# A Mamba layer's convolution of B and C: four taps' products made at once, moved by ScalarE, summed by one product

## The chip, the cores and the metric

One core of one Trainium2 chip runs the whole program in one launch. The metric is the device time of an execution in microseconds (us). TensorE, VectorE, ScalarE, GpSimd and the DMA queues each run a program of their own, in order, and wait for each other through semaphores. TensorE has two clock levels, 1.2 and 2.4 GHz; the profile gives the granted clock as a share of 2.4.

## The reference, cut to what matters

Eight sequences of 512 tokens with 128 features pass through a mixture-of-experts layer, a state-space (Mamba-2) layer and the same mixture-of-experts layer again, each added to its input. The change lies in the second. Its start, from the reference:

```python
zxbcdt = jnp.einsum('bld,ed->ble', u, W_in)
z, xBC, dt = ...          # 128, 128 + 16 + 16, and 8 columns
xBC = conv(xBC, conv_w)   # per channel, 4 taps over time, padded by 3 at the left
xBC = silu(xBC + conv_b)
x, Bm, Cm = ...           # 128, 16 and 16 columns
y = _ssd(x * dt, A * dt, Bm, Cm, chunk=32) + x * Dskip
y = layernorm(concat([y, z])) @ W_out.T
```

B and C have 16 channels each. A convolution over time with 4 taps can be made as four products with the same input, each with the weights of one tap and the input shifted by one token more.

## The kernel before

Channels lie on the 128 partitions and the 512 tokens of a sequence along the row. The normalised input of the layer is kept as two parts, a high one (`m_xh`) and a low one (`m_xl`), each with 3 zero columns ahead of the tokens. A product of full precision is made of three matmuls over 512 columns (`split_mm`, L61): high weights by high input (L64), high by low (L65), low by high (L66).

`conv(out, w, p, done, taps)` (L1587) makes a convolution with such triples, one per tap, all into the same PSUM bank, with the input shifted by the tap's number. For x it is `conv_x` with the weights `wx`, for B and C `conv_bc` with `wbc`. The weights of a tap are W_in's rows scaled by that tap. For B and C, 80 of the 128 output rows are used: C four times (one copy for each chunk of a tile) and B once. `bc_out` on ScalarE (L1182) applies the bias and SiLU to these rows and writes `m_Cc` (64 rows) and `m_Bc` (16 rows).

The layer runs as steps, one per sequence: step 0 is written out among the last instructions of the first mixture-of-experts layer, steps 1 to 6 are a loop (`run_middle`, two steps a turn), and step 7 (`last`) is written out among the first instructions of the next layer. Each engine has a `step(s, p)` in which the order of its work is written by hand. In step s TensorE turns the output of sequence s-1 (`y_turn`, `output`), convolves sequence s, and starts sequence s+1 (`x_turn`, `times`, `sums`). ScalarE copies or applies functions: `m_xh` of s+1 (`x_high`), the two exps, `m_xc` (`x_out`), `m_yT` of s-1 (`y_copy`), `m_xskip` (`x_skip`), `m_Cc` and `m_Bc`, then sixteen small copies that spread `m_xdt` into `m_XB` (`spread_x`), and last the four normalised tiles of sequence s+2 (`norm.scaled`, `mamba_xn`). VectorE makes `m_xl`, the y of s-1, the softplus of the time steps of s+1 as a chain of short operations up to `m_at_own`, then `residual(s - 1)`, `m_xdt`, the decays and the masked products. GpSimd makes the powers and spreads the decays.

Semaphores count sequences: `now(engine, sem, s)` waits for the work of sequence s, `before(engine, sem, s)` for that of s-1. PSUM has eight banks; bank 7 holds the second group of segment sums (`PSEG[1]`) and the turned y (`PYT`), bank 4 the convolution of B and C (`PBC`) among others.

Of the kernel before, what the change touches and what calls it, by code (L numbers as in the profile page):

```python
# [589 lines left out]
def constants():  # L590
# [25 lines left out]
        "own_chunk": row[:, None] // STATE == block,  # L616
        "head_of": row[:, None] // HDIM == np.arange(HEADS)}
# [128 lines left out]
class MambaWeights:  # L746


    def __init__(self, nc, R, ins, ctx):
# [27 lines left out]
        self.tx, self.tbc = tmp("tx", [P, TAPS, D]), tmp("tbc", [P, TAPS, D])  # L777
# [17 lines left out]
    def clear(self, dve):  # L795
        dve.memset(self.rbc[:, :], 0.0).then_inc(self.cleared, 1)
        dve.memset(self.cw_bc[:, :], 0.0).then_inc(self.cleared, 1)
        dve.memset(self.R["cb_bc"][:, :], 0.0).then_inc(self.cleared, 1)
        dve.memset(self.share[:, :], 1.0 / (2 * HALF))

    def sync(self, sp):
# [14 lines left out]

        for r in range(BLOCKS + 1):
            src = C0 if r < BLOCKS else B0
            rows = slice(r * STATE, (r + 1) * STATE)
            loads += [(self.rbc[rows, :], W_in[src:src + STATE, :]),  # L820
                      (self.cw_bc[rows, :], conv_w[src - HALF:src - HALF + STATE, 0, :]),
                      (R["cb_bc"][rows, :], col(conv_b[src - HALF:src - HALF + STATE]))]
# [6 lines left out]
        sp.wait_ge(self.cleared, 3)  # L829
# [5 lines left out]
    def scalar_taps(self, act):  # L835
        act.wait_ge(self.rows_in, self.loads[0])
        act.activation(self.R["after_r"][:, :], self.R["after"], ACT.Copy)
        for t in range(TAPS):
            act.activation(self.tbc[:, t, :], self.rbc[:, :], ACT.Identity, scale=self.cw_bc[:, t:t + 1])
# [16 lines left out]
    def scalar_bc(self, act):  # L856
        act.wait_ge(self.turned, 1)
        act.activation(self.R["wbc_hi"][:, :], self.bc_bank[:, :], ACT.Copy).then_inc(self.high_parts, 1)
# [97 lines left out]
class MambaSignals:  # L956


    def __init__(self, nc, ctx):
        def sems(names):  # L960
# [16 lines left out]
def mamba_stage(nc, R, ctx, signals, norm, loading):  # L977
# [7 lines left out]
    def sems(names):  # L985
# [15 lines left out]
    xc, Cc, Bc = sb("xc", [P, L]), sb("Cc", [NC, L]), sb("Bc", [STATE, L])  # L1001
    xdt, xdec, xskip = sb("xdt", [P, L]), sb("xdec", [P, L]), sb("xskip", [P, L])
# [22 lines left out]
    PYT = bk[7]  # L1025
# [5 lines left out]
     seg0_ready, seg1_ready, y_ready, st_ready, stt_ready, yoff_ready, yt_ready, o_ready) = signals.tensor  # L1031
    (xh_ready, exp_ready, decay_ready, carry_ready, xc_ready, cb_ready, e0_ready, e1_ready, states_copied,
     xb_ready, yT_ready, xskip_ready) = signals.scalar
# [102 lines left out]
    def scalar(act):  # L1136
# [44 lines left out]

        def bc_out(s):  # L1182
# [29 lines left out]
        def step(s, p):  # L1212
# [15 lines left out]
         o.cleared, o.step) = (x_high, dt_exp, decays, carries, states_copy, y_copy, x_out, x_skip, bc_out, exps, spread_x,  # L1228
                               cleared, step)
# [319 lines left out]
    def tensor(pe):  # L1549
# [50 lines left out]
        def segments(s, first):  # L1600
# [5 lines left out]
            if not first:  # L1606

                before(pe, yT_ready, s - 1)
# [105 lines left out]
        def conv_bc(s, p, taps=range(TAPS)):  # L1714
            conv(PBC[:, :], "wbc", p, bc_ready, taps)
# [34 lines left out]
        def step(s, p):  # L1750
# [667 lines left out]
```

## Time and profile before

| | us |
|---|---|
| runs of the kernel, median of 3 | 416.19 |
| lowest and highest | 415.41, 416.52 |
| the profiled execution's own time | 417.45 |
| its span, first to last instruction | 415.6 |
| busy in the span: TensorE | 397.0 (96%) |
| VectorE | 335.3 (81%) |
| ScalarE | 278.2 (67%) |
| GpSimd | 230.1 (55%) |
| mean granted clock of TensorE | 0.979 |

In the profile's rows the engines are PE (TensorE matmul), PEld (TensorE weight load), DVE (VectorE), ACT (ScalarE) and POOL (GpSimd). A timeline row has the start in us from the span's start, the duration in us from the first to the last end of what the row merges, the engine, the line, the operation, `out<-in`, shapes and count. On one engine an operation can start before the row of the one ahead of it has ended, since its pipeline overlaps them: the distance of two starts tells how long an operation holds the engine. A matmul with float32 operands is recorded as two, so a row of four such matmuls says x8. Text in square brackets at a row's end is the idle time ahead of it and what ended it.

### The profile page before, as it was taken

Reading aid. Unit: us, or ns where it says so; the run is one execution under the profiler, and the core shown is the slowest. Engines: PE = TensorE matmul, PEld = TensorE weight load, DVE = VectorE, ACT = ScalarE, POOL = GpSimd, SP = SyncE. Lnnn points to the kernel's source line nnn. Section 1 sums busy time; section 2 is a strip of 40 time slices with the busy share of each in tenths; the row PEclk is TensorE's granted clock in tenths of the full one; section 3 lists DMA queues with packets and bytes.
Section 4 is the critical chain, followed back from the end, with each engine's and each line's share of the span. In section 5 each row is a group of like instructions: output and inputs, shape, how many; then the busy total and the mean of one; then the engine's idle time right before and its main releaser. Section 6 shows DMA issues by size and latency. Waiting matters only on the chain.

```text
span 415.6 us, 9212 instructions
## 1 busy us (share of the span) xinstructions
PE 397.0 (96%) x2622; PEld 322.3 (78%) x2622; DVE 335.3 (81%) x1174; ACT 278.2 (67%) x573; POOL 230.1 (55%) x268
## 2 busy tenths in 40 slices
PE   6889999999999899999999999999999999999995
PEld 2667877877778788888888888888778777877783
DVE  6798898889888867686969696867788999898973
ACT  3666666667678864959595867786556666667562
POOL 5356756665753582727273645564166666656662
PEclk9989999999999959999999999989999999999999
DMA  8500000000000000000000000000000000000001
GB/s 210 165 5 1 2 0 0 0 0 0 0 1 2 0 2 2 0 2 2 0 0 0 0 0 0 0 0 2 2 0 1 28 25 15 10 25 25 6 21 51
DMA packets 14569, 6.31 MB, mean 15 GB/s; under 512 B 4984, under 2 KB 14416, under 8 KB 14544
## 3 DMA queue, kind: packets, MB, share of 16 engines
q1 hardware_dynamic: 14112, 5.93, 5.2%
q8 instruction: 11, 0.18, 0.2%
q10 hardware_dynamic: 432, 0.09, 0.1%
q14 instruction: 14, 0.11, 0.1%
HBM read 3.92 MB, written 2.10 MB: 14 GB/s over the span
## 4 chain that ended last, share of the span: by engine, by line
PE 64%; DVE 18%; issue 10%; ACT 4%; POOL 1%; DVEq 1%; DMA 1%; POOLq 0%; ACTq 0%
PE bank L64 11%; PE bank L66 11%; PE bank L65 11%; DVE ffn_eq L180 4%; PE bank L1552 4%; PE bank L531 3%; DVE ffn_h L443 2%; PE bank L504 2%; PE bank L1626 2%; PE bank L1680 2%; PE bank L254 2%; PE bank L1639 2%; PE bank L1596 2%; PE bank L274 2%; PE bank L1705 1%
## 5 line engine op out<-in xcount | busy, mean ns | idle before, releaser
L362 POOL TENSOR_TENSOR ffn_hl<-ffn_h,ffn_hh 128x512 fp32r<-128x512 f32 x78 | 100.8, 1292 | 65.8 <-ACT ffn_hh L397 65.8
L389 ACT ACTIVATE ffn_sil<-bank 128x512 f32<-128x512 f32 x80 | 47.8, 598 | 63.6 <-PE bank L66 63.5
L397 ACT ACTIVATE ffn_hh<-ffn_h 128x512 fp32r<-128x512 f32 x80 | 50.3, 629 | 6.2 <-DVE ffn_h L443 4.2
L443 DVE TENSOR_TENSOR ffn_h<-ffn_pr,bank 128x512 f32<-128x512 f32 x64 | 43.6, 681 | 5.5 <-issue 1.6
L436 DVE TENSOR_TENSOR ffn_pr<-ffn_sil,bank 128x512 f32<-128x512 f32 x64 | 43.2, 676 | 4.4 <-ACT ffn_sil L389 4.4
L1205 ACT ACTIVATE m_XB<-m_xdt 32x128 f32<-32x128 f32 x124 | 38.1, 307 | 1.6
L64 PE MATMUL bank<-ffn_hh,wd_hi 128*128 128x512 f32 x80 | 36.5, 456 | 2.6 <-POOL ffn_hl L362 2.6
L1077 POOL TENSOR_TENSOR m_rstd<-m_ve,const 128x4 f32<-128x4 f32 x8 | 8.3, 1034 | 54.9 <-DVE m_ve L1356 54.9
L143 ACT ACTIVATE ffn_xn<-X,ffn_shift,ffn_rstd 128x128 f32 (+1 forms) x68 | 29.2, 481 | 4.8 <-POOL ffn_shift L126 4.7
L64 PE MATMUL bank<-ffn_xh,wg_hi 128*128 128x512 f32 x80 | 32.4, 405 | 0.0
L64 PE MATMUL bank<-ffn_xh,wu_hi 128*128 128x512 f32 x80 | 31.8, 398 | 0.0
L66 PE MATMUL bank<-ffn_xh,wg_lo 128*128 128x512 f32 x80 | 31.8, 397 | 0.0
L66 PE MATMUL bank<-ffn_xh,wu_lo 128*128 128x512 f32 x80 | 31.7, 397 | 0.0
L65 PE MATMUL bank<-ffn_xl,wu_hi 128*128 128x512 f32 x80 | 31.7, 396 | 0.0
L66 PE MATMUL bank<-ffn_hh,wd_lo 128*128 128x512 f32 x80 | 31.6, 395 | 0.0
L65 PE MATMUL bank<-ffn_xl,wg_hi 128*128 128x512 f32 x80 | 31.5, 394 | 0.0
L65 PE MATMUL bank<-ffn_hl,wd_hi 128*128 128x512 f32 x80 | 31.4, 393 | 0.0
L531 PE MATMUL bank<-ffn_gT,spread_gates 128*128 128x512 f32 x64 | 27.1, 424 | 2.3 <-ACT ffn_gT L383 0.8
L284 POOL TENSOR_TENSOR ffn_ed<-const,ffn_dm 128x4 f32<-128x4 f32 x16 | 16.6, 1040 | 14.4 <-DVE ffn_dm L198 14.2
L123 POOL TENSOR_TENSOR ffn_rstd<-ffn_ve,const 128x4 f32<-128x4 f32 x18 | 18.3, 1017 | 8.2 <-DVE ffn_ve L118 8.2
L531 PEld LDWEIGHTS bank<-ffn_gT,spread_gates 128*128 128x128 f32 x64 | 12.0, 187 | 12.3 <-DVE ffn_h L443 7.9
L1242 DVE TENSOR_TENSOR m_xl<-bank,m_xh 128x512 fp32r<-128x512 f32 x8 | 5.5, 690 | 18.4 <-ACT m_xh L1140 18.4
(247 smaller groups left out, 1162.5 us busy)
## 6 DMA issues: line engine op xcount, KB each, us to landing
X<-L_attn_u SPq DMA_DIRECT2D x8, 256.0 KB, 4.4
out<-X SPq DMA_DIRECT2D x8, 256.0 KB, 2.3
const<-constants SPq DMA_DIRECT2D x1, 414.0 KB
wg_in<-L_ffn_routed_w SPq DMA_DIRECT2D x1, 256.0 KB, 4.1
wu_in<-L_ffn_routed_w SPq DMA_DIRECT2D x1, 256.0 KB, 3.5
wd_in<-L_ffn_routed_w SPq DMA_DIRECT2D x1, 256.0 KB, 4.3
wo_rows<-L_attn_W_out SPq DMA_DIRECT2D x1, 128.0 KB
rbc<-L_attn_W_in SPq DMA_DIRECT2D x5, 8.0 KB
```

The lines of the kernel that those rows point to most:

```text
L64: pe.matmul(out, w_hi, x_hi, start=start, stop=False)
L65: pe.matmul(out, w_hi, x_lo, start=False, stop=False)
L66: return pe.matmul(out, w_lo, x_hi, start=False, stop=stop)
L123: pool.tensor_tensor(self.rstd[p][:, :], self.ve[p][:, :], self.mhalf, ALU.pow).then_inc(self.rstd_ready, 1)
L143: i = act.activation(self.xn[p][:, t:t + 1, :], self.x(s, t), ACT.Identity, bias=self.shift[p][:, t:t + 1], scale=self.rstd[p][:, t:t + 1])
L362: pool.tensor_tensor(hl[c][:, :], h[c][:, :], hh[c][:, :], ALU.subtract).then_inc(self.hl_ready, 1)
L389: act.activation(sil[b][:, :], self.PG[b][:, :], ACT.Silu).then_inc(self.sil_ready, 1)
L397: act.activation(hh[c][:, :], h[c][:, :], ACT.Copy).then_inc(self.hh_ready, 1)
L436: dve.tensor_tensor(out[:, :], sil[b][:, :], PU[b][:, :], ALU.mult).then_inc(self.prod_ready, 1)
L443: dve.tensor_tensor(h[c][:, :], pr[b][:, :], PB[:, :], ALU.mult).then_inc(self.h_ready, 1)
L531: pe.matmul(PB[:, :], R["spread_gates"][:, (c - 1) * P:c * P], gT[p][:, :], start=True, stop=True)\
L1205: i = act.activation(dst, src, ACT.Copy)
```

## The change

The four taps' products of B and C are made at once. The weight tile `wbc` now has 128 columns instead of 512: for each tap 32 columns, B's 16 and C's 16. `bc_taps` is one `split_mm` of the unshifted input into bank 7; its rows 32k to 32k+31 are the products of tap k. `move_taps` on ScalarE copies each group of 32 rows to the tile `m_moved`, shifted by 3-k columns. `bc_sum` is one float32 product of a constant 0/1 matrix, `sum_taps`, with `m_moved`: it adds the four taps and repeats C four times, into the same 80 rows as before.

In a step `bc_taps(s + 1)` stands after `xc_turn(s)`, ahead of the sums of the decays; `move_taps(s + 1)` stands after `spread_x(s)` on ScalarE; `bc_sum(s)` stands after `y_turn(s - 1)`. On ScalarE `bc_out` now stands ahead of `x_skip`. The second segment sum waits for `taps_moved`, since the taps lie in its bank. Weight loads and transposes are changed to match: two memsets and two small DMAs fewer, one transpose instead of four. Row, branch and semaphore declarations are left out below.

```diff
+        "sum_taps": (row[:, None] % (2 * STATE) == np.where(row < BLOCKS * STATE, STATE + row % STATE, row % STATE))
+                    [:, 0:(BLOCKS + 1) * STATE],
...
-        for name, n in (("wz", P + D), ("wx", W), ("wbc", W)):
+        for name, n in (("wz", P + D), ("wx", W), ("wbc", P)):
...
     def turn_bc(self, pe):
         pe.wait_ge(self.taps_ready, 1)
-        for t in range(TAPS):
-            i = pe.transpose(self.bc_bank[:, t * P:(t + 1) * P], self.tbc[:, t, :], self.R["ident"])
-        i.then_inc(self.turned, 1)
+        pe.transpose(self.bc_bank[:, 0:P], self.tbc[:, :], self.R["ident"]).then_inc(self.turned, 1)
...
+    moved = sb("moved", [P, L])
...
-    PYT = bk[7]
+    PYT, PTAPS = bk[7], bk[7]
...
+        def move_taps(s, bank=PTAPS):
+
+            now(act, taps_made, s)
+            before(act, bc_ready, s)
+            for k in range(TAPS):
+                rows = slice(k * 2 * STATE, (k + 1) * 2 * STATE)
+                i = act.activation(moved[rows, PAD - k:], bank[rows, 0:L - PAD + k], ACT.Copy)
+            i.then_inc(taps_moved, 1)
...
             x_out(s)
             y_copy(s - 1)
+            bc_out(s)
             x_skip(s)
-            bc_out(s)
             spread_x(s)
+            move_taps(s + 1)
             norm.scaled(act, s + 2, p)
...
             if not first:
 
-                before(pe, yT_ready, s - 1)
+                now(pe, taps_moved, s)
             segment(s, 1, seg1_ready)
...
-        def conv_bc(s, p, taps=range(TAPS)):
-            conv(PBC[:, :], "wbc", p, bc_ready, taps)
+        def bc_taps(s, p, bank=PTAPS):
+
+            split_mm(pe, bank[:, :], R["wbc_hi"][:, :], R["wbc_lo"][:, :], xh[p][:, PAD:], xl[p][:, PAD:], True, True)\
+                .then_inc(taps_made, 1)
+
+        def bc_sum(s):
+
+            now(pe, taps_moved, s)
+            pe.matmul(PBC[0:NC + STATE, :], R["sum_taps"], moved[:, :], start=True, stop=True).then_inc(bc_ready, 1)
...
             y_turn(s - 1)
             wait_part(s)
-            conv_bc(s, p, range(TAPS - 1))
+            bc_sum(s)
             output(s - 1)
-            conv_bc(s, p, [TAPS - 1])
             wait_exps(s, 0)
             xc_turn(s)
+            bc_taps(s + 1, 1 - p)
             sums(s + 1)
...
     m.x_out(0, ffn1.PU[0])
+    m.move_taps(0, ffn1.PG[0])
     f1.out_copy(last)
...
     m.spread_x(0, [2], 2)
+    m.move_taps(1)
     norm_m.scaled(act, 2, 0)
...
     m.y_copy(last - 1)
+    m.bc_out(last)
     ffn2.routing.x_high(act, 0, 0, mamba.decay_bank)
     m.x_skip(last)
-    m.bc_out(last)
...
     m.conv_x(0, 0, [0, 1], ffn1.PU[0])
+    m.bc_taps(0, 0, ffn1.PG[0])
     f1.down(last, 2)
...
-    m.conv_bc(0, 0, [0])
     weights.centre(pe)
     f1.out_seen(last)
     m.x_turn(1, 1)
     m.sums(0)
-    m.conv_bc(0, 0, [1])
+    m.bc_sum(0)
...
-    m.conv_bc(0, 0, [2, 3])
...
     m.sums(1)
+    m.wait_exps(0, 1)
+    m.bc_taps(1, 1)
     m.chunk_parts(0)
...
-    m.conv_bc(last, 1, [0, 1])
+    m.bc_sum(last)
     m.output(last - 1)
-    m.conv_bc(last, 1, [2])
     r2.router(pe, 0, 0, mamba.decay_bank)
-    m.conv_bc(last, 1, [3])
```

TensorE in a loop step of the kernel before, from the third of the four taps of B and C (the two ahead of it are the same three rows each) to the decays' sums; `wo_y` is the output product, `m_xc` the turn of x:

```order
L64 MATMUL bank<-m_xh,wbc_hi 128x512
L65 MATMUL bank<-m_xl,wbc_hi 128x512
L66 MATMUL bank<-m_xh,wbc_lo 128x512
L1639 MATMUL bank<-wo_y,m_yT 128x128 x4
L64 MATMUL bank<-m_xh,wbc_hi 128x512
L65 MATMUL bank<-m_xl,wbc_hi 128x512
L66 MATMUL bank<-m_xh,wbc_lo 128x512
L1552 MATMUL bank<-const,m_xc 128x128 x4
L1576 MATMUL bank<-m_at,const 128x32
```

The same place in the changed kernel, from the turn of y (`wd_half_in`):

```order
L1568 MATMUL bank<-const,wd_half_in 128x128 x4
L1738 MATMUL bank<-m_moved,const 80x512
L1655 MATMUL bank<-wo_y,m_yT 128x128 x4
L1568 MATMUL bank<-const,m_xc 128x128 x4
L64 MATMUL bank<-m_xh,wbc_hi 128x512
L65 MATMUL bank<-m_xl,wbc_hi 128x512
L66 MATMUL bank<-m_xh,wbc_lo 128x512
L1592 MATMUL bank<-m_at,const 128x32
```

Between the turn of y and the output product stands one matmul in place of nine; the one triple left has gone behind the turn of x.

ScalarE in a loop step of the kernel before, from SiLU of x (`m_xc`) to the normalised tiles:

```order
L1175 ACTIVATE m_xc<-bank,cb_x 128x512
L1168 ACTIVATE m_yT<-bank 128x512
L1180 ACTIVATE m_xskip<-m_xc,skip 128x512
L1186 ACTIVATE m_Cc<-bank,cb_bc 64x512
L1187 ACTIVATE m_Bc<-bank,cb_bc 16x512
L1205 ACTIVATE m_XB<-m_xdt 32x4x2x16 x16
L142 ISA
L143 ISA
L143 ACTIVATE mamba_xn<-X,mamba_shift,mamba_rstd 128x128
```

And of the changed kernel:

```order
L1181 ACTIVATE m_xc<-bank,cb_x 128x512
L1174 ACTIVATE m_yT<-bank 128x512
L1201 ACTIVATE m_Cc<-bank,cb_bc 64x512
L1202 ACTIVATE m_Bc<-bank,cb_bc 16x512
L1186 ACTIVATE m_xskip<-m_xc,skip 128x512
L1220 ACTIVATE m_XB<-m_xdt 32x4x2x16 x16
L1194 ACTIVATE m_moved<-bank 32x509
L1194 ACTIVATE m_moved<-bank 32x510
L1194 ACTIVATE m_moved<-bank 32x511
L1194 ACTIVATE m_moved<-bank 32x512
L142 ISA
L143 ISA
```

Four copies stand between the spreading copies and the normalised tiles, and B and C come ahead of `m_xskip`.

ScalarE around step 0 in the changed kernel, where before `ffn_oT` (the copy of the first layer's last output) came right after `m_xc`:

```order
L1181 ACTIVATE m_xc<-bank,cb_x 128x512
L1194 ACTIVATE m_moved<-bank 32x509
L1194 ACTIVATE m_moved<-bank 32x510
L1194 ACTIVATE m_moved<-bank 32x511
L1194 ACTIVATE m_moved<-bank 32x512
L402 ACTIVATE ffn_oT<-bank 128x512
L1186 ACTIVATE m_xskip<-m_xc,skip 128x512
L1146 ACTIVATE m_xh<-bank 128x512
```

The copies of the taps of sequence 0 have come between the two.

## Rows read from the trace of the kernel before

**Rows 1.** The page: TensorE's clock by slice.
```profile
PEclk9989999999999959999999999989999999999999
```

**Rows 2.** ScalarE over one step: start, duration, line, out<-in [idle before].
```profile
196.37 0.59 ACT L1140 ACTIVATE m_xh<-bank 128x512 fp32r<-128x512 f32 x1
...
202.34 0.69 ACT L1175 ACTIVATE m_xc<-bank,cb_x 128x512 f32<-128x512 f32 x1
202.93 0.59 ACT L1168 ACTIVATE m_yT<-bank 128x512 f32<-128x512 f32 x1
203.41 0.72 ACT L1180 ACTIVATE m_xskip<-m_xc,skip 128x512 f32<-128x512 f32 x1
205.90 0.68 ACT L1186 ACTIVATE m_Cc<-bank,cb_bc 64x512 f32<-64x512 f32 x1 [1.76 <-PE bank L66]
...
207.29 5.09 ACT L1205 ACTIVATE m_XB<-m_xdt 32x128 f32<-32x128 f32 x16
212.42 1.65 ACT L143 ACTIVATE mamba_xn<-X,mamba_shift,mamba_rstd 128x128 f32 x4
...
215.75 0.58 ACT L1162 ACTIVATE m_STs<-bank 64x512 f32<-64x512 f32 x1
216.23 0.59 ACT L1140 ACTIVATE m_xh<-bank 128x512 fp32r<-128x512 f32 x1
```

**Rows 3.** VectorE in the same step.
```profile
204.52 0.28 DVE L1300 TENSOR_TENSOR m_at_own<-m_dt,own_rate 128x128 f32<-128x128 f32 x1
205.33 1.13 DVE L1379 SCALAR_TENSOR_TENSOR X<-bank,m_rstd,X 128x128 f32 x4 [0.53 <-PE bank L1639]
206.37 0.68 DVE L1404 TENSOR_TENSOR m_xdt<-bank,m_dt 128x512 f32<-128x512 f32 x1
```

**Rows 4.** TensorE in the same step.
```profile
201.92 0.48 PE L64 MATMUL bank<-m_xh,wbc_hi 128*128 128x512 f32 x1
...
204.11 1.05 PE L1639 MATMUL bank<-wo_y,m_yT 128*128 128x128 f32 x8
204.91 0.48 PE L64 MATMUL bank<-m_xh,wbc_hi 128*128 128x512 f32 x1
...
205.69 0.60 PE L1552 MATMUL bank<-const,m_xc 128*128 128x128 f32 x4
...
210.53 1.16 PE L1680 MATMUL bank<-m_Gm,const 128*128 128x128 f32 x8
211.53 1.00 PE L1687 MATMUL bank<-m_Bm,m_xdec 128*128 128x64 f32 x8
...
217.60 0.28 PE L1568 MATMUL bank<-wdt_parts,m_xh 128*128 128x16 f32 x1
```

**Rows 5.** ScalarE: around step 0, the high parts of steps 1 and 6, the last step.
```profile
132.77 0.59 ACT L402 ACTIVATE ffn_oT<-bank 128x512 f32<-128x512 f32 x1
...
146.56 0.59 ACT L1195 ACTIVATE wu_in<-bank 128x512 f32<-128x512 f32 x1
...
155.75 0.60 ACT L1140 ACTIVATE m_xh<-bank 128x512 fp32r<-128x512 f32 x1 [0.18 <-PE bank L1552]
...
255.92 0.59 ACT L1140 ACTIVATE m_xh<-bank 128x512 fp32r<-128x512 f32 x1
...
276.20 0.59 ACT L1162 ACTIVATE m_STs<-bank 64x512 f32<-64x512 f32 x1 [0.78 <-PE bank L1552]
```

**Rows 6.** TensorE: step 0's turn of sequence 1, step 6, the last step.
```profile
134.22 0.60 PE L1552 MATMUL bank<-const,mamba_xn 128*128 128x128 f32 x4
...
270.77 1.98 PE L1680 MATMUL bank<-m_Gm,const 128*128 128x128 f32 x8
...
288.19 0.39 PE L1552 MATMUL bank<-const,m_Bc 16*128 16x16 f32 x4 [0.41 <-ACT m_Bc L1187]
```

**Rows 7.** Two stretches: us, busy of PE, PEld, DVE, ACT, POOL, clock.
```profile
200.00:220.00 20.00, 19.62 (x188) 16.78 (x187) 15.13 (x60) 14.92 (x34) 10.40 (x13) 1.00 0.00 0
270.00:271.00 1.00, 1.00 (x5) 0.74 (x5) 0.66 (x4) 0.96 (x4) 1.00 (x2) 0.50 0.00 0
```

More of the change, by code:

```diff
@@ L815, in sync @@
                  (self.cw_x[:, :], conv_w[0:HALF, 0, :]), (R["cb_x"][:, :], col(conv_b[0:HALF]))]
+        for k in range(TAPS):
+            rows = slice(k * 2 * STATE, (k + 1) * 2 * STATE)
+            loads += [(self.rbc[rows, :], W_in[B0:B0 + 2 * STATE, :]),
+                      (self.cw_bc[rows, :], conv_w[HALF:HALF + 2 * STATE, 0, :])]
         for r in range(BLOCKS + 1):
@@ L819, in sync @@
             rows = slice(r * STATE, (r + 1) * STATE)
-            loads += [(self.rbc[rows, :], W_in[src:src + STATE, :]),
-                      (self.cw_bc[rows, :], conv_w[src - HALF:src - HALF + STATE, 0, :]),
-                      (R["cb_bc"][rows, :], col(conv_b[src - HALF:src - HALF + STATE]))]
+            loads += [(R["cb_bc"][rows, :], col(conv_b[src - HALF:src - HALF + STATE]))]
         small = [(self.alog[:, :], row(ins["L0_attn_A_log"])), (self.dskip[:, :], row(ins["L0_attn_Dskip"])),
@@ L838, in scalar_taps @@
         for t in range(TAPS):
-            act.activation(self.tbc[:, t, :], self.rbc[:, :], ACT.Identity, scale=self.cw_bc[:, t:t + 1])
+            rows = slice(t * 2 * STATE, (t + 1) * 2 * STATE)
+            act.activation(self.tbc[rows, :], self.rbc[rows, :], ACT.Identity, scale=self.cw_bc[rows, t:t + 1])
             i = act.activation(self.tx[:, t, :], self.rx[:, :], ACT.Identity, scale=self.cw_x[:, t:t + 1])
@@ L1069, in clear @@
                 pool.memset(xl[p][:, 0:PAD].bitcast(F32), 0.0)
+            pool.memset(moved[:, 0:PAD], 0.0)
             pool.memset(carry[:, :, 0:1], 0.0)
@@ L1180, in x_skip @@
             act.activation(xskip[:, :], xc[:, :], ACT.Identity, scale=R["skip"][:, 0:1]).then_inc(xskip_ready, 1)
+        def move_taps(s, bank=PTAPS):
+            now(act, taps_made, s)
+            before(act, bc_ready, s)
+            for k in range(TAPS):
+                rows = slice(k * 2 * STATE, (k + 1) * 2 * STATE)
+                i = act.activation(moved[rows, PAD - k:], bank[rows, 0:L - PAD + k], ACT.Copy)
+            i.then_inc(taps_moved, 1)
         def bc_out(s):
@@ L1227, in scalar @@
         (o.x_high, o.dt_exp, o.decays, o.carries, o.states_copy, o.y_copy, o.x_out, o.x_skip, o.bc_out, o.exps, o.spread_x,
-         o.cleared, o.step) = (x_high, dt_exp, decays, carries, states_copy, y_copy, x_out, x_skip, bc_out, exps, spread_x,
-                               cleared, step)
+         o.cleared, o.move_taps, o.step) = (x_high, dt_exp, decays, carries, states_copy, y_copy, x_out, x_skip, bc_out, exps,
+                                            spread_x, cleared, move_taps, step)
         return o
@@ L1712, in conv_x, with wait_turned @@
             conv(bank[:, :], "wx", p, x_ready, taps)
-        def conv_bc(s, p, taps=range(TAPS)):
-            conv(PBC[:, :], "wbc", p, bc_ready, taps)
+        def bc_taps(s, p, bank=PTAPS):
[4 more added lines that the diff above has]
+            pe.matmul(PBC[0:NC + STATE, :], R["sum_taps"], moved[:, :], start=True, stop=True).then_inc(bc_ready, 1)
+        def wait_turned(s):
+            now(pe, yT_ready, s)
         def wait_exps(s, g):
@@ L1774, in tensor @@
         o = Ops()
-        (o.x_turn, o.times, o.sums, o.totals, o.conv_x, o.conv_bc, o.segments, o.states_turn, o.states_out, o.y_turn, o.output,
+        (o.x_turn, o.times, o.sums, o.totals, o.conv_x, o.bc_taps, o.bc_sum, o.wait_turned, o.segments, o.states_turn, o.states_out, o.y_turn, o.output,
          o.z_and_output, o.xc_turn, o.groups, o.chunk_parts, o.own_part, o.wait_exps, o.wait_part, o.wait_scan, o.wait_masked,
@@ L1778, in tensor @@
          o.step) = (
-             x_turn, times, sums, totals, conv_x, conv_bc, segments, states_turn, states_out, y_turn, output, z_and_output,
+             x_turn, times, sums, totals, conv_x, bc_taps, bc_sum, wait_turned, segments, states_turn, states_out, y_turn, output, z_and_output,
              xc_turn, groups, chunk_parts, own_part, wait_exps, wait_part, wait_scan, wait_masked, wait_times_read, wait_done,
```

18 lines of the change are left out of this document (8 added, 10 removed).

## The prediction

> **What bounds the kernel now.** I read the page first (clock by slice), then the busy time of a stretch, then the timelines of ScalarE, VectorE and TensorE over one step of the state-space stage, and last the waits at both ends of that stage. The stretch from 200 to 220 us, about one step, has TensorE busy 19.62 of 20 us, VectorE 15.13 and ScalarE 14.92 [rows 7]. By shares TensorE is the bound, and ScalarE has 5 us to spare per step. The timelines say more. From sequence to sequence the high part of x (`m_xh`) starts at 196.37 and at 216.23, 19.86 us apart [rows 2]. From 207.29 on ScalarE runs without a gap: sixteen spreading copies, the four scaled tiles `mamba_xn`, a table load, the decays, the copy of the states, and `m_xh` at 216.23; that is 8.94 us [rows 2]. What follows `m_xh` is in line too: 0.59 us later VectorE makes the low part (0.69 us), and TensorE's `times` begins at 217.60 [rows 4], 1.37 us after 216.23. So two loops of nearly equal length run side by side. One is TensorE's own work. The other is ScalarE's run from `m_XB` to `m_xh`, then VectorE's run from `m_xl` to `m_xdt`. ScalarE's idle time lies elsewhere, such as the 1.76 us ahead of `m_Cc` [rows 2], not in the run where the change puts its copies.
>
> **TensorE's part.** Removed per step: nine matmuls from 201.92 to 204.11 and three from 204.91 to 205.69 [rows 4], so 2.19 + 0.78 = 2.97 us. Added: three matmuls of the same form, taken as 0.78, and one float32 product over 512 columns. The trace has none at that place; four float32 products of 128 columns each, over the same 512 columns, take from 210.53 to 211.53, 1.00 us [rows 4]. I take 1.00; the three split passes of 0.78 are its lower bound. TensorE has 2.97 - 1.78 = 1.19 us less to do per step. What this uncovers: `output` waits for `m_yT`. That copy ends at 203.52 [rows 2], and the nine matmuls hid it. Now the sum alone stands there, from 201.92 to about 202.92, so TensorE waits 0.6 us.
>
> **ScalarE's part.** Four copies from PSUM of 509 to 512 columns. Back to back, a copy of 512 columns holds the engine 0.48 us (`m_yT` at 202.93, the next at 203.41; `m_STs` at 215.75, the next at 216.23, and that one has 64 partitions, so fewer lanes buy nothing) [rows 2]. Four are 1.93 us. Below: nothing shorter over 512 columns stands in the rows. Above: the Silu rows hold it 0.69 us each (the pair from 205.90 to 207.29 takes 1.39), so 2.77. I take 1.93, the row that is a plain copy from PSUM.
>
> The Trainium skill, "ScalarE: Activation LUTs", section "What ACT_TABLE_LOAD costs", gives an ACTIVATE 186 ns plus 0.833 ns per column, with 93 ns of overlap back to back; an estimate from that page is 0.52 us a copy, 2.08 us for four. By it each step would be 0.15 us longer than by the rows; the rows' 0.48 us decides.
>
> **What the reorder gives back.** With the sum ready by about 203.1, `bc_out` runs right after `m_yT`, from 203.41 to 204.80, and `x_skip` (0.72) until 205.52 [rows 2]. But `spread_x` waits for `m_xdt`, and VectorE makes that after the residual. The residual waited for `output` until 205.33 [rows 3]. Now `output` starts at 203.55 and ends by 204.60 (1.05, [rows 4]), and the residual is then held by VectorE's own chain: `m_at_own` ends at 204.80 [rows 3]. Residual at 204.82, `m_xdt` 1.04 later at 205.86, done 206.54, `spread_x` at 206.57 in place of 207.29. The gain is 0.72 us.
>
> **The new loop.** 19.86 - 0.72 + 1.93 = 21.07 us from `m_xh` to `m_xh`, +1.21 per step. TensorE has about 18.4 us of work in it (19.62 less 1.19), so it no longer bounds. It waits for `mamba_xn`, now written 1.2 us later while its own work ends about 0.6 earlier, and for `m_STs` behind it. The new wait of segment 1 on the moved taps costs nothing, as the copies stand ahead of `mamba_xn` on ScalarE and `x_turn` waits for `mamba_xn` before it. What is queued behind the copies is all of that: `mamba_xn`, decays, `m_STs`, `m_xh`, exps.
>
> **The sum**, against the profiled execution's 417.45 us (span 415.6):
> - Steps 1 to 6: five intervals from 155.75 to 255.92 are 100.17 us [rows 5]; at 21.07 they are 105.35: +5.2.
> - Step 6 to the last: `m_STs` came 276.20 - 255.92 = 20.28 us after `m_xh` [rows 5] and will come 21.07 - 0.48 = 20.59 after it: +0.3.
> - Step 0: here ScalarE makes its four copies ahead of `ffn_oT`, at 132.77 [rows 5]. With 0.78 of taps ahead in TensorE's order, `m_xc` ends some 0.6 later, and `ffn_oT` follows 1.93 after that: about 135.3, done 135.9. `x_turn(1)` waits for `ffn_oT` to be read and stood at 134.22 [rows 6]: +1.7. The chain `m_xh`, `times`, softplus, `bc_out` comes later by the same. Then TensorE must wait for the second exp, which ended at 147.15 [rows 5] and moves to about 148.8, past where it would arrive by some 0.6, and makes 0.78 of taps. Together +3.1 (1.0, if the stage's later slack takes most of it, to 5, if half clock doubles TensorE's part).
> - Last step: the wait of 0.41 for `m_Bc` goes [rows 6], since B is ready early: -0.4. The layer before: three transposes fewer, at 0.60 for four as of `m_xc` [rows 4]: -0.3. The two memsets and two DMAs fewer stand at the kernel's start beside the loads; nothing.
> - Clock: at 269 us the granted clock fell to 0.50 for some slices [rows 7], with TensorE hardly idle; the group product behind `m_Gm` took 1.98 us there against 1.16 [rows 6, 4]. The page shows it at 0.5 in a whole slice about step 0 as well [rows 1]. TensorE will be idle some 2.6 of 21 us per step, twice near `x_turn` and `segments`, so I expect one such fall more: +1.
>
> 5.2 + 0.3 + 3.1 - 0.4 - 0.3 + 1 = +8.9: 426.35 for the profiled execution. The median of the runs shown (416.19) is 1.26 below it, so 425.1.
>
> **Rivals.**
> *TensorE stays the bound and the copies hide.* For it: 96% busy on the page and 5 us of idle ScalarE per step. Against it: the unbroken run of 8.94 us. It would need about 1.9 us of slack between `m_XB` and `m_xh`'s reader, and the rows show none. It gives 1.19 x 6 = 7.1 less in the steps and 0.4 in the last, with step 0 even: 408 to 409. It decides if `m_xdt` comes 1.2 us earlier than I have it and the copies cost under 1.2. Chance 0.07.
> *The copies are half hidden.* If `m_xdt` were ready when `x_skip` ends, 205.52, the loop would be 19.86 - 1.77 + 1.93, +0.2 a step; with step 0 at +1 to +3, 416.5 to 421. VectorE's gapless chain up to `m_at_own` speaks against it. Chance 0.12, a third of it within the bound of no change.
> *The clock falls in most steps.* A fall in the conv of x delays `m_xc`, `m_yT` and all behind by up to 1.9 us (eight 512-column passes, each 0.24 us longer at half clock); six of those on my sum are 434 to 437. For it: 97% busy was not enough to prevent one fall. Against: the taps and the sum are dense 512-column work, and most waits are under 1 us, as was the 0.41 [rows 6]. Chance 0.13.
> Beside the rows on the fall stands the Trainium skill, "TensorE: Matmul & The Clock Gate", section "What's actually happening": the gate goes to 1.2 GHz after idle time. By it idle time is the risk, which fits the side of this rival.
>
> **The numbers.** Forecast 0.68; rivals 0.07, 0.12, 0.13. My own case spans 420 (step 0 cheap, no falls) to 431 (copies at 0.69 in the steps, +0.84 x 6). The range 418 to 432 leaves out the first rival, the lower half of the second and most of the third. Faster by over 0.3% (about what a measurement of this kernel tells from no change): 0.08. Within: 0.05. Slower: 0.87.
>
> **What would show it.** After: `m_xh` to `m_xh` at 21.0 to 21.2 us; ScalarE without a gap from `m_XB` through the four `m_moved` (about 0.48 each) to `m_xh`; `m_XB` begins right at the end of `m_xdt`; TensorE's `x_turn` waits 0.5 to 1 us for `mamba_xn`, `output` for `m_yT` about 0.6; TensorE busy below 90% of a step; `ffn_oT` near 135.3. Wrong if TensorE stays busy to 97%, if `m_xdt` comes earlier, if the copies take another time, or if the clock differs.

## The result, and the profile after

The changed kernel takes **438.81 us** (median of 4 runs, 437.46 to 439.75); the kernel before, on the same chip, took 416.36 (4 runs, 415.41 to 417.78). The ratio is 1.0503, with a 95% interval of 1.0447 to 1.056: slower by 5%. The prediction had the direction, with 425.1 and a range up to 432; the time lies 6.8 us above that range. The profiled execution took 439.13 us (span 436.3), 21.68 more than that of before (417.45, span 415.6).

The page of the changed kernel, busy time by engine and the clock by slice, answers to [rows 1]:
```profile
PE 397.7 (91%) x2563; PEld 316.8 (73%) x2563; DVE 331.4 (76%) x1172; ACT 297.6 (68%) x605; POOL 229.1 (53%) x269
...
PEclk9999999999999689999998999898699999999999
```
The clock line has six digits below 9, where before it had three: two about step 0, one each near 234 and 278 us, and two side by side in the last step. The two about step 0 are no new fall: the kernel before had one of the same length at the same time. Eleven us of it, before and then after (columns as in [rows 7]):
```profile
146.00:157.00 11.00, 10.85 (x104) 9.26 (x103) 6.94 (x17) 7.38 (x17) 9.01 (x10) 0.53 0.01 1
146.00:157.00 11.00, 10.22 (x72) 8.85 (x70) 7.38 (x21) 9.34 (x21) 6.28 (x9) 0.54 0.00 0
```
Read in windows of 1 us, the changed kernel's clock was below full at 146 to 157, 183 to 187, 227 to 232, 272 to 276, 292 to 297 and 303 to 314 us; before, from step 0 on, only at 146 to 157 and 269 to 273 us, and once more at 26 to 31.

ScalarE over one step, to be laid beside [rows 2]:
```profile
203.61 0.59 ACT L1146 ACTIVATE m_xh<-bank 128x512 fp32r<-128x512 f32 x1
...
210.16 0.59 ACT L1174 ACTIVATE m_yT<-bank 128x512 f32<-128x512 f32 x1
210.64 0.67 ACT L1201 ACTIVATE m_Cc<-bank,cb_bc 64x512 f32<-64x512 f32 x1
...
212.03 0.72 ACT L1186 ACTIVATE m_xskip<-m_xc,skip 128x512 f32<-128x512 f32 x1
213.89 5.09 ACT L1220 ACTIVATE m_XB<-m_xdt 32x128 f32<-32x128 f32 x16 [1.14 <-DVE m_xdt L1420]
219.01 2.39 ACT L1194 ACTIVATE m_moved<-bank 32x509 f32<-32x509 f32 x4
221.42 1.65 ACT L143 ACTIVATE mamba_xn<-X,mamba_shift,mamba_rstd 128x128 f32 x4
...
225.23 0.59 ACT L1146 ACTIVATE m_xh<-bank 128x512 fp32r<-128x512 f32 x1
```
From `m_XB` at 213.89 to `m_xh` at 225.23 ScalarE has no gap, as before; the run is 11.34 us long, where it was 8.94. `m_Cc` no longer waits. A step at full clock is 225.23 - 203.61 = 21.62 us; it was 19.86.

VectorE in the same step, beside [rows 3]:
```profile
211.76 0.28 DVE L1316 TENSOR_TENSOR m_at_own<-m_dt,own_rate 128x128 f32<-128x128 f32 x1
212.14 1.13 DVE L1395 SCALAR_TENSOR_TENSOR X<-bank,m_rstd,X 128x128 f32 x4
213.18 0.68 DVE L1420 TENSOR_TENSOR m_xdt<-bank,m_dt 128x512 f32<-128x512 f32 x1
```
The residual follows `m_at_own` and waits for nothing on TensorE any more, and `m_XB` begins 0.03 us after `m_xdt` ends: the chain that the prediction described.

TensorE in the same step, beside [rows 4]:
```profile
209.21 1.02 PE L1738 MATMUL bank<-m_moved,const 128*80 128x512 f32 x2
210.81 1.16 PE L1655 MATMUL bank<-wo_y,m_yT 128*128 128x128 f32 x8 [0.57 <-ACT m_yT L1174]
...
223.21 0.63 PE L1568 MATMUL bank<-const,mamba_xn 128*128 128x128 f32 x4 [1.31 <-ACT mamba_xn L143]
...
225.39 1.16 PE L1642 MATMUL bank<-m_STs,m_Cm 64*128 64x128 f32 x8 [0.60 <-ACT m_STs L1168]
```
It now waits for ScalarE at three places, 2.5 us a step; before, its only wait in such a step was 0.33 us for VectorE's `m_Mg` (it is still there). Over the whole step TensorE is busy 18.75 of 21.62 us:
```profile
203.61:225.23 21.62, 18.75 (x179) 15.23 (x179) 14.31 (x58) 17.26 (x39) 10.28 (x13) 1.00 0.00 0
```

The last step, ScalarE's copy of the states and then TensorE (before, the two long waits here were not there; only the 0.41 of [rows 6] and two of 0.2 were):
```profile
291.49 0.58 ACT L1168 ACTIVATE m_STs<-bank 64x512 f32<-64x512 f32 x1
```
```profile
292.13 1.56 PE L1642 MATMUL bank<-m_STs,m_Cm 64*128 64x128 f32 x8 [2.57 <-ACT m_STs L1168]
...
302.36 0.28 PE L273 MATMUL bank<-rw_parts,ffn_xh 128*128 128x16 f32 x1 [1.92 <-DVE ffn_xl L265]
...
306.35 2.05 PE L1687 MATMUL bank<-m_Cc,m_Bc 16*128 16x128 f32 x8
...
315.30 0.63 PE L1568 MATMUL bank<-const,m_state 128*64 128x128 f32 x4
```
Behind each of the two waits stands a stretch at half clock (columns as in [rows 7]):
```profile
294.00:296.00 2.00, 2.00 (x6) 1.52 (x6) 1.75 (x6) 1.85 (x3) 0.00 (x0) 0.50 0.00 0
303.00:314.00 11.00, 11.00 (x76) 10.38 (x79) 6.16 (x23) 6.56 (x20) 0.00 (x0) 0.54 0.01 2
```

Step 0, ScalarE and then TensorE, beside [rows 5, 6]:
```profile
133.01 2.37 ACT L1194 ACTIVATE m_moved<-bank 32x509 f32<-32x509 f32 x4
135.40 0.60 ACT L402 ACTIVATE ffn_oT<-bank 128x512 f32<-128x512 f32 x1
...
159.44 0.58 ACT L1146 ACTIVATE m_xh<-bank 128x512 fp32r<-128x512 f32 x1
...
269.40 0.59 ACT L1146 ACTIVATE m_xh<-bank 128x512 fp32r<-128x512 f32 x1
```
```profile
136.05 0.66 PE L1568 MATMUL bank<-const,mamba_xn 128*128 128x128 f32 x4 [1.97 <-ACT ffn_oT L402]
145.10 0.39 PE L1568 MATMUL bank<-const,m_Bc 16*128 16x16 f32 x4 [2.71 <-ACT m_Bc L1202]
```

So the 21.68 us split at three marks: 159.44 - 155.75 = 3.7 up to step 1's `m_xh`; 109.96 - 100.17 = 9.8 in the five intervals to 269.40; 7.1 from there to the turn of the last step's states (45.90 us to 315.30, against 38.76 before); nothing behind it (121.0 against 120.9); and 1.0 outside the span. The five intervals are 21.61, 22.56, 21.62, 22.55 and 21.62: two of them hold a fall of the clock and are 0.93 longer. In the kernel before, the same five were 20.76, 19.86, 19.86, 19.87 and 19.82; the first began at 155.75, with the clock still at half:
```profile
176.51 0.59 ACT L1140 ACTIVATE m_xh<-bank 128x512 fp32r<-128x512 f32 x1
```
So a step at full clock is 1.76 us longer, 8.8 for five; the two falls add 1.9, and the longer first interval of before takes 0.9 off.

### The profile page after: what moved, and what is told of

Its sections match the earlier page's. It is cut to its first block, busy times and chain, and to the rows that moved or that the text cites. A ratio compares the mean times of both kernels' runs of the same rounds, so it can differ in the third digit from the quotient of the medians.

```text
span 436.3 us, 9140 instructions
## 1 busy us (share of the span) xinstructions
PE 397.7 (91%) x2563; PEld 316.8 (73%) x2563; DVE 331.4 (76%) x1172; ACT 297.6 (68%) x605; POOL 229.1 (53%) x269
## 4 chain that ended last, share of the span: by engine, by line
PE 44%; DVE 21%; ACT 16%; issue 15%; DVEq 1%; DMA 1%; POOL 1%; POOLq 0%; ACTq 0%
PE bank L64 9%; PE bank L66 8%; PE bank L65 8%; ACT m_XB L1220 6%; DVE ffn_eq L180 3%; PE bank L531 3%; DVE ffn_h L443 2%; PE bank L504 2%; ACT L1156 2%; ACT mamba_xn L143 2%; PE bank L1568 2%; PE bank L274 2%; PE bank L254 1%; DVE X L1395 1%; DVE ffn_pr L436 1%
```

## The experiments

Each ratio is to runs of the kernel before that were taken beside the experiment. Their medians were 417.7 to 418.2 us, where beside the result it was 416.36; so a median of an experiment and the 438.81 of the changed kernel can be compared only to about 2 us, and the profiled executions are compared by their rows.

**One copy only.** The copies' own price in a step, with TensorE's part of the change kept. B and C then lack three of their taps; the rest of `m_moved` is cleared once at the start.
```
-            for k in range(TAPS):
+            for k in (TAPS - 1,):
```


> The changed kernel with one of the four copies of each step (the last tap's) left, so three taps are missing from B and C. Theory (the loop of ScalarE and VectorE from the spreading copies to the high part of x bounds a step, and each copy lies in it): three copies of 0.60 us fewer, so the distance from high part to high part falls from 21.62 to about 19.8 us, 9 us over five intervals, 1 to 2 us in step 0 and 1.8 in the last step, and some falls of the clock go as TensorE waits less: 421 to 427 us. Rival (TensorE's new order or the float32 sum costs the time, the copies are hidden in ScalarE's idle time): within 2 us of the changed kernel, 437 to 440.

Measured: 423.4 us (419.52 to 424.63), ratio to before 1.0114 (1.0043 to 1.0186). ScalarE:
```profile
218.17 0.59 ACT L1146 ACTIVATE m_xh<-bank 128x512 fp32r<-128x512 f32 x1
228.36 5.09 ACT L1220 ACTIVATE m_XB<-m_xdt 32x128 f32<-32x128 f32 x16 [1.14 <-DVE m_xdt L1420]
233.47 0.59 ACT L1194 ACTIVATE m_moved<-bank 32x512 f32<-32x512 f32 x1
237.90 0.59 ACT L1146 ACTIVATE m_xh<-bank 128x512 fp32r<-128x512 f32 x1
```
The step is 19.73 us, 1.89 below the 21.62 of the changed kernel; three copies of 0.60 are 1.80. Nearly all of the copies' time is on the path. With one copy left the step is about as long as before the change, though TensorE has less work: the three other copies are what the steps pay for.

**The copies in the kernel before.** The other corner: ScalarE's copies without TensorE's saving.
```
             spread_x(s)
+            for k in range(TAPS):
+                rows = slice(k * 2 * STATE, (k + 1) * 2 * STATE)
+                act.activation(R["spare"][k][rows, PAD - k:], xc[rows, 0:L - PAD + k], ACT.Copy)
             norm.scaled(act, s + 2, p)
```


> The kernel before, with four unread copies of 32 partitions on ScalarE at the end of each step (sizes and place those of the changed kernel, read from the conv's output in SBUF); TensorE keeps all its products. It splits a step's +1.75 us (21.61 against 19.86 at full clock) into what the copies cost and what the products' removal gives. Theory: ScalarE's work from m_xdt to the next m_xh is on the path whole, so a step becomes 19.86 + 2.39 = 22.2, and the removal of the products gave back only 0.6 of their 2.4 or more; time 428 to 434. Rival: TensorE's work covers most of the copies here, a step is 19.9 to 21.2, and the changed kernel's steps got longer by its new waits instead.

Measured: 440.53 us (437.68 to 443.59), ratio 1.057 (1.0456 to 1.0684), above the expected 428 to 434. Of the two intervals without a fall of the clock the first, right behind step 0, took 22.80 us and the second 22.41 (`m_xh` at 177.87 and 200.28), near the expected 22.2: 19.86 plus the 2.54 of these copies, which read SBUF. The copies, in the next step:
```profile
217.87 2.54 ACT L1226 ACTIVATE ffn_h<-m_xc 32x509 f32<-32x509 f32 x4
```
Three of the five intervals held a fall and took 23.95, 23.93 and 23.95. So a fall cost 1.5 us here, against 0.93 in the changed kernel. TensorE waits in each step here too (1.4 to 1.7 for `mamba_xn`, 0.6 to 0.7 for `m_STs`). That a fall costs more because TensorE has its full work is likely, but no run shows it apart. With 0.15 taken off for the dearer copies, the changed kernel's step of 21.62 against 22.26 here gives the worth of the other half of the change at full clock: 0.64 us a step, where the copies cost 2.4.

**Why four copies take 2.39 and not 1.93.** Three kernels whose copies go to four separate tiles: with their own rows, with 32 rows from partition 0, and with all 128 rows.
```
-            move_taps(s + 1)
+            move_apart(s + 1)
...
+            for k in range(TAPS):
+                rows = slice(k * 2 * STATE, (k + 1) * 2 * STATE)
+                i = act.activation(R["spare"][k][rows, PAD - k:], bank[rows, 0:L - PAD + k], ACT.Copy)
```
The second has `rows = slice(0, 2 * STATE)`, the third `rows = slice(0, P)`. The sum's tile is not refreshed in the steps then, so B and C are not the reference's.

> In the steps the four copies write four separate tiles instead of one, each still its own 32 partitions (0, 32, 64, 96); the tile that the sum reads is not refreshed in the steps, so B and C are not the reference's. The question is why four copies held ScalarE 2.38 us (0.60 each, end to end) where other copies of 512 columns came every 0.48. Theory 'one tile': copies that write the same tile follow each other only when the write is through; then the four take 1.93 here. Theory 'start row': a change of the first partition costs the overlap; then 2.38 again, and m_xh to m_xh stays at 21.6.

> As the run before, but each of the four copies reads and writes 32 partitions from partition 0 on (four tiles, so B and C are not the reference's). Theory 'start row': 1.93 for the four, and a step 0.45 shorter than in the changed kernel (21.15). Theory 'few rows or the source' (32 partitions, or a read that begins inside the bank's row, cost the overlap): 2.38 again.

> As the run before, but each of the four copies moves all 128 partitions (four tiles, B and C not the reference's). Theory 'start row' and theory 'few rows': 1.93 for the four. If it is 2.38 in all three, the pace is that of copies from a bank in a row whatever their rows, and the row of 0.48 that the prediction took was of another kind.

Measured, in this order, one execution each (439.19, 437.16 and 433.54 us; single runs that hold different numbers of clock falls, so only the rows are compared). The copies and the instruction behind them, ScalarE, own rows:
```profile
219.74 2.39 ACT L1194 ACTIVATE ffn_h<-bank 32x509 f32<-32x509 f32 x4
222.15 1.65 ACT L143 ACTIVATE mamba_xn<-X,mamba_shift,mamba_rstd 128x128 f32 x4
```
32 rows from partition 0:
```profile
220.56 2.02 ACT L1194 ACTIVATE ffn_h<-bank 32x509 f32<-32x509 f32 x4
222.61 1.65 ACT L143 ACTIVATE mamba_xn<-X,mamba_shift,mamba_rstd 128x128 f32 x4
```
All rows:
```profile
218.54 2.06 ACT L1194 ACTIVATE ffn_h<-bank 128x509 f32<-128x509 f32 x4
220.63 1.65 ACT L143 ACTIVATE mamba_xn<-X,mamba_shift,mamba_rstd 128x128 f32 x4
```
Separate tiles change nothing (2.39), so the theory of one tile falls. The same first partition gives 2.02 with 32 rows and 2.06 with 128, so the number of rows is not it either. What costs is the first partition: a copy whose neighbour begins at the same one (0) holds the engine 0.48 us, since the next starts about 0.1 before it has ended; each of the four that begin at 0, 32, 64 and 96 holds it 0.60, and nothing overlaps. That is 0.12 us, three times in a row. The source and the target begin at the same partition in all these copies, and none of the runs has copies that all begin at the same partition other than 0; so whether the change or the start away from 0 costs the overlap, and on which side, is not shown. The step at full clock follows: 21.28 us with rows from 0 (`m_xh` at 205.14 and 226.42), 21.64 with own rows (204.32 and 225.96). From the first copy to `mamba_xn` it is 2.05 where I had said 1.93: the last copy does not overlap `mamba_xn`, another 0.12. Together 0.36 + 0.12 = 0.48, the whole miss of 2.41 against 1.93.

The Trainium skill, "ScalarE: Activation LUTs", section "What ACT_TABLE_LOAD costs", gives 186 ns + 0.833 ns per column for an ACTIVATE with immediate scale and bias, and about 93 ns of overlap back to back. An estimate by it is 0.61 us for 512 columns with no overlap and 0.52 with it. The rows lie near both: 0.60 for the copies with changing rows, 0.48 where the first partition stays.

**Step 0's order.** The copies of step 0 behind `x_high(1)`, its sum behind `times(1)`.
```
-    m.move_taps(0, ffn1.PG[0])
     f1.out_copy(last)
...
     m.x_high(1, 1)
+    m.move_taps(0, ffn1.PG[0])
...
-    m.bc_sum(0)
     weights.z_to_output(pe)
...
     m.times(1, 1, ffn1.PU[0])
+    m.bc_sum(0)
```


> Only step 0 is reordered: its four copies stand behind the high part of step 1's x instead of ahead of the feed-forward's out copy, and the sum product behind step 1's times. Steps 1 to 7 are as in the changed kernel. Theory: step 0's +3.7 us are ScalarE's four copies ahead of the out copy (2.4) and TensorE's 2.7 us wait for B's bias copy; with them moved, step 1's m_xh is done by 156.5 (159.4 in the changed kernel), and the time is 2.5 to 3.2 shorter, 435.5 to 436.5. Rival: another wait (the step's own Cc and Bc, now later) takes the room: 438 to 439, with m_xh at 158 or later.

Measured: 435.36 us (434.17 to 435.94), ratio 1.0389 (1.0313 to 1.0465). Step 1's `m_xh`:
```profile
156.31 0.59 ACT L1146 ACTIVATE m_xh<-bank 128x512 fp32r<-128x512 f32 x1
```
It is 3.1 us earlier than in the changed kernel, and 3.45 us go from the median. So 3.1 of step 0's 3.7 us come from where its copies and its sum stood. The run moves both, but 2.2 us are already there at the `m_xh` before (134.58 against 136.75), ahead of the sum: these are the copies ahead of `ffn_oT`, for which TensorE waited 1.97. The other 0.9 is not split between the two. TensorE's wait for B stays (2.38 us), and step 1's `m_xh` is still 0.6 later than the 155.75 of before; that rest is not taken apart.

**The last step's order.** The router's high part ahead of `bc_out`.
```
     m.y_copy(last - 1)
-    m.bc_out(last)
     ffn2.routing.x_high(act, 0, 0, mamba.decay_bank)
+    m.bc_out(last)
```


> The changed kernel with one edit in the last step: the high part of the next layer's router input is again copied ahead of B and C on ScalarE. Theory (in the last step TensorE idles 1.92 us for that router input, and the clock is at half from 302.9 to 312.7 us because of it): the wait shrinks below 0.7 us; if the fall behind it goes too, 4 us faster (434 to 436), if another fall stays, 0.5 to 1 us. Rival (the loss of the last step stems only from the late copy of the states): less than 0.4 us faster.

Measured: 435.08 us (431.61 to 436.27), ratio 1.0392 (1.0326 to 1.0458). From step 6's `m_xh` (271.14) to the turn of the last states it is 41.00 us, against 45.90. The wait for `m_STs` and a fall behind it are still there; the router's wait and the fall behind it are gone:
```profile
293.85 1.93 PE L1642 MATMUL bank<-m_STs,m_Cm 64*128 64x128 f32 x8 [2.58 <-ACT m_STs L1168]
...
312.14 0.63 PE L1568 MATMUL bank<-const,m_state 128*64 128x128 f32 x4
```
```profile
294.00:301.00 7.00, 7.00 (x21) 5.57 (x22) 3.79 (x20) 3.58 (x7) 1.21 (x2) 0.51 0.00 0
301.00:312.00 11.00, 10.42 (x139) 9.23 (x137) 8.41 (x29) 9.63 (x25) 3.44 (x6) 1.00 0.01 2
```

**TensorE kept at work.** Unread products of 512 columns where it waits; the changed kernel's order is kept.
```
+        def busy(p, n):
+            for _ in range(n):
+                pe.matmul(PX[:, :], R["wx_hi"][:, 0:P], xh[p][:, PAD:], start=True, stop=True)
...
             wait_scan(s)
+            busy(p, 4)
             x_turn(s + 1, 1 - p)
...
+    m.wait_scan(last)
+    m.busy(1, 9)
```
and ten ahead of `groups(0)`, seven ahead of the last step's router.

> The changed kernel with idle TensorE kept at work: matmuls of 512 columns whose result nobody reads, four ahead of each step's turn of x, nine ahead of the last step's product with the states, ten ahead of step 0's groups, seven ahead of the last step's router. Theory (some 7 us of the 21.7 lost are TensorE at half clock behind idle time): granted clock 1.00 from 140 to 318 us and 430 to 434 us. Rival (the half clock is hidden behind ScalarE's and VectorE's loop): clock 1.00 and no change or up to 3 us slower, 438 to 442.

Measured: 432.62 us (432.35 to 433.71), ratio 1.0348 (1.0308 to 1.0389); granted clock 0.975. The time is as expected, the clock is not. In the last step it holds, and there the 45.90 us shrink to 39.94 (`m_xh` at 271.01, the states' turn at 310.95), 1.2 more than the 38.76 of before. That the time came as expected is partly luck. Step 0 came out 2.6 us longer (step 1's `m_xh` at 162.01), the five intervals 1.0 shorter, and only the end 6.0 shorter. In step 0 and in the steps the clock fell again, partly at other places (137 to 148, 174 to 179, 229 to 233, 273 to 278):
```profile
137.00:146.00 9.00, 9.00 (x38) 7.43 (x38) 4.90 (x18) 4.68 (x8) 4.53 (x6) 0.51 0.00 0
292.00:318.00 26.00, 24.60 (x214) 19.83 (x213) 16.37 (x68) 18.30 (x42) 6.84 (x10) 1.00 0.01 2
```

**The copies on VectorE, both ends reordered.**
```
+            for k in range(TAPS):
+                rows = slice(k * 2 * STATE, (k + 1) * 2 * STATE)
+                i = dve.tensor_copy(moved[rows, PAD - k:], PTAPS[rows, 0:L - PAD + k])
+            i.then_inc(taps_moved, 1)
...
             masked_product(s, 1)
+            move_taps(s + 1)
```
with the two edits of order shown above.

> The changed kernel with the steps' four copies on VectorE, behind its last masked product, where it idles 5.2 us; in step 0 they stand on ScalarE behind the high part of sequence 1 and the sum behind the time steps; in the last step the router's high part is ahead of B and C again. Theory (ScalarE's loop sets the step): the loop loses the copies and keeps the 0.7 us that the early B and C give, 19.2 to 19.9 us a step, and the whole takes 408 to 417 us. Rival (the copies cost the same wherever they stand, since the second segment sum waits for them): 21 us a step or more and 425 to 438.

Measured: 422.62 us (419.96 to 424.0, 7 runs), ratio 1.009 (1.0053 to 1.0128). The time misses the expected 408 to 417; the step does not. Two `m_xh` of a step without a fall, 19.63 us apart:
```profile
177.93 0.59 ACT L1146 ACTIVATE m_xh<-bank 128x512 fp32r<-128x512 f32 x1
197.56 0.59 ACT L1146 ACTIVATE m_xh<-bank 128x512 fp32r<-128x512 f32 x1
```
VectorE's copies and the wait that they bring to TensorE, in the same step:
```profile
195.27 2.78 DVE L1502 COPY m_moved<-bank 32x509 f32<-32x509 f32 x4
```
```profile
198.20 0.47 PE L1622 MATMUL bank<-m_Rg1hi,after_r 128*128 128x512 f32 x1 [0.45 <-DVE m_moved L1502]
```
Dearer copies on the other engine, 2.78 against 2.39, give a step 2.0 us shorter: the path was ScalarE's. At 19.63 the loop is a little shorter than the 19.86 of before. The intervals with a fall in the conv of x took 21.15 to 21.33, three of five, and they undo it: the five together are 102.84 us, against 100.17 before.

**The same with TensorE's waits filled.** The first adds two repeated products ahead of each step's segment 0, unread products in step 0 and nine in the last step; the second leaves out those of the steps.
```
+            if not first:
+                for _ in range(2):
+                    pe.matmul(PSEG[0][:, :], R["after_r"][:, :], Rg[0][0][:, :, :].rearrange("p c l -> p (c l)"),
+                              start=True, stop=True)
             segment(s, 0, seg0_ready)
...
+    m.busy(0, 9)
     m.groups(0)
+    m.busy(0, 3, m.seg1)
...
+    m.wait_scan(last)
+    m.busy(1, 9)
```


> The steps' copies on VectorE, the ends reordered (as in the run with both), and TensorE kept at work where it waited: two repeated products ahead of segment 0 of each step (for its 0.45 us wait for the copies), nine unread products at step 0's wait for B, three at step 0's wait for the mask, nine where the last step waits for the states. Theory: that run's 422.6 was made of steps of 19.6 us and of six falls of the clock, each worth 1.5 us in a step and 3 us in step 0; waits of TensorE bring them. With the waits filled, 411 to 416, the granted clock above 0.985, and the time below that of the kernel before. Rival: the clock falls whether TensorE waits or works; then four or more falls remain and the time is 420 to 424.

> As the run before, without the two repeated products in each step: the steps' 0.45 us wait stays. Theory: falls of the clock only in the steps (every second one, 1.5 us each); step 0 and the last step at full clock: 416 to 420. Rival (the clock falls whatever TensorE does): equal to the run before it, within 1 us.

Measured: the first 417.26 us (415.05 to 419.83, 12 runs), ratio to before 1.0002 (0.9963 to 1.004); the second 419.8 (418.24 to 421.79), ratio 1.0059 (1.0027 to 1.0091). The clock line of the first:
```profile
PEclk8999999999999999998999999999999999999999
```
From step 0 on one fall is left in the first (188 to 193 us; clock 0.99 over the span) and two in the second (178 to 186, 260 to 265; 0.983), against six in the run without fills. The rival that the clock falls all the same does not hold as it stood, and neither does the gain I had put on it: the first is above its 411 to 416. Its intervals are 20.08, 20.91 (with the fall), 19.88, 19.61 and 19.69, together 100.17, just what the five took before. It is as fast as the kernel before, not faster. That is no matter of the falls that are left: its one execution with a granted clock of 1.0 took 415.05 us, and the one of the kernel before, of 29 beside it, took 413.14; that is one execution of each.

**The kernel before, filled in step 0.**
```
+    m.busy(0, 2)
     m.groups(0)
+    m.busy(0, 3, m.seg1)
```


> The kernel before with unread products in step 0 (two at the wait for B, three at the wait for the mask) and nine in the last step where it waits for the scan. In the kernel before, the clock is at its lower level from 146 to 157 us, behind waits of 0.43 and 0.78. Theory: with these filled the clock holds and the time is 2.5 to 4 us shorter, 412 to 414. Rival: the fall comes all the same, and the fills cost their own time: 416 to 419.

The kernel that ran has only the products of step 0; the nine in the last step, which the expectation names, are not in it.

Measured: 417.03 us (414.32 to 419.95, 12 runs), ratio 0.9982 (0.9948 to 1.0017): no difference that can be told. The two waits of step 0 are gone, but TensorE now waits 1.76 us for `m_Mg`, up to 151.23. The fall of 146 to 157 us came later and shorter (152 to 157), right behind that wait, and another stands at 289 to 293:
```profile
146.00:150.00 4.00, 3.26 (x26) 2.69 (x25) 3.27 (x8) 3.90 (x11) 2.48 (x4) 1.00 0.00 0
150.00:156.00 6.00, 4.64 (x77) 3.93 (x78) 3.41 (x9) 3.27 (x7) 6.00 (x7) 0.73 0.02 3
```
The expectation of 412 to 414 missed. The median granted clock rose, from 0.978 to 0.988, and the time stayed: here the products cost about what the clock gave back. What the last step's products would give in the kernel before was not run.

## Why the prediction was wrong

**Right: what bounds a step.** That ScalarE's unbroken run from `m_XB` to `m_xh` would take the copies whole, and that TensorE at 96% busy would not hide them, is what decided the direction. The profile shows the run unbroken, and three runs bear it out: one copy instead of four takes 1.89 off a step, the same copies in the kernel before add 2.55 to it (22.41 against 19.86), and copies on VectorE take 2.0 off.

**Right: the reorder's gain.** `m_XB` begins 10.28 us after `m_xh` (203.61 to 213.89); it was 10.92, and the prediction had 10.20. The gain is 0.64 in place of 0.72.

**Wrong: the copies' price.** "Four are 1.93 us" was 2.41 up to `mamba_xn`. The rows it came from were copies that begin at the same partition as their neighbour; these four begin at 0, 32, 64 and 96. This is +0.48 a step, 2.4 us over the five intervals. A step at 21.07 + 0.48 + 0.08 is 21.63; the trace has 21.62.

**Nearly right: step 0.** +3.1 less 0.3 was forecast and +3.7 came. `ffn_oT` stood at 135.40 (forecast 135.3). The reordered step 0 shows that the place of the copies and of the sum makes 3.1 of it.

**Wrong: the last step.** The prediction had +0.3 for the late `m_STs` and -0.4 for the wait that goes, so -0.1; the trace has +7.1. The prediction took over the steps' reasoning and did not go through the last step's own order, which differs in two ways. First, `m_STs` came 291.49 - 269.40 = 22.09 us after `m_xh`, where 20.59 was forecast (0.48 the copies, 0.93 a fall of the clock, 0.09 the rest); and with no `x_turn` ahead of the segments here, TensorE spends its whole wait on it, 2.57 us at one place. Second, the router's `ffn_xh` now stands behind `m_Cc` and `m_Bc` on ScalarE, which made 1.92 of waiting out of none. Both waits have a stretch at half clock behind them. The run with TensorE kept at work, where the clock held from 292 to 318, takes +1.2 here with both waits' causes in place; the run with the router's part moved up, where one fall is left, takes +2.2. So about 6 of the 7.1 us are the clock. The router's wait and the fall behind it make 4.9 of the 7.1, the larger part.

**Wrong: the clock.** "One such fall more: +1" was four more from step 0 on: two inside the five intervals, 0.93 each, and two in the last step. The sum also lost clock time that the kernel before already had. It put 5 x 21.07 in place of 100.17, whose first interval is 20.76 and not 19.86, and 20.59 in place of 20.28, where a step without a fall has 19.38 (196.37 to 215.75). The second is the cost of the fall at 269 to 273, and the changed kernel has one in its place (272 to 276). So about 0.9 went out twice before 1 was added. The rival "the clock falls in most steps" (434 to 437) came nearest in time. Its mechanism was only half there: two of five intervals held a fall, and they cost 0.93 each rather than up to 1.9.

The sum with measured terms, for the profiled execution: 3.7 + 9.8 + 7.1 + 1.0 outside the span = 21.6, against the forecast of 8.9. Of the 12.7 missing, 7.2 are the last step, 4.6 the steps (2.4 the copies' price, 1.9 falls, 0.3 the rest), 0.9 step 0 and 1.0 lies outside the span; the forecast's own clock term of 1 goes off.

**Open.** What makes the clock fall at one step and not at the next. The falls move by steps from run to run; fewer come where TensorE waits less (six, two, one in the profiles of the three kernels with VectorE's copies; median clock 0.969, 0.986 and 0.99), yet the changed kernel with unread products still had four. One of those four began at 137 us, behind a wait of 1.97 us for `ffn_oT`; the same wait of 1.97 us in the changed kernel (at 136.05) had full clock behind it up to 145. And the fall at 269 us of the kernel before had no wait over 0.33 us in the 35 us ahead of it.

## What to carry to other kernels

Where an engine with a low busy share has an unbroken run that carries work from one iteration to the next, whatever is put into that run is paid whole; look for the gaps, not the share. Price a moved operation by rows that stand to each other as the moved ones will, with the same first partitions and not only the same width. Go through the first and last iteration of a pipelined loop in their own order: here the end alone cost 7.1 us, where the five steady intervals together cost 9.8.

## What the runs showed of the hardware

- ScalarE's copies of 512 columns from PSUM hold it 0.60 us each when they begin at partitions 0, 32, 64 and 96 in turn, into one tile or four (four: 2.39), and about 0.48 when all begin at 0, with 32 or 128 partitions (four: 2.02 and 2.06).
- A fall of TensorE's clock to 0.50 inside the loop mostly lasted some 4 us. It cost 0.93 us in the changed kernel and about 1.5 in the kernels with TensorE's full work or with VectorE's copies. One that lasted 8 us (178 to 186) made its interval 2.9 us longer; one that came late in its interval (174 to 179) left that interval at 21.67, no longer than without. In step 0 it lasted 5 to 11 us from kernel to kernel, behind the router's wait 11 us.
- In the changed kernel the falls at 183 and 227 us stood some microseconds behind waits of 1.3 and 0.6 us; the waits of the step between, 1.1 and 0.7 (at 201.50 and 203.77), had none behind them. The Trainium skill, "TensorE: Matmul & The Clock Gate", section "A second HAM failure mode: psum-queue depth-cycling", tells of a kernel in which short idle times between groups of products, coming often, made the clock go down and up again. This case's clock did the same, six times from step 0 on; that TensorE's short waits bring it about is not shown here, as the waits without a fall tell.
- VectorE's four copies of 32 partitions from PSUM took 2.78 us, ScalarE's 2.39.
